# Cross-attention and a block-quantized feed-forward layer on eight cores: two subtractions on GpSimd, and another order of loads and programs

### What is the reference?

```python
def block_quant(v, m_bits, bk):             # m_bits 3, bk 32
    vb = v.reshape(*lead, K // bk, bk)
    amax = jnp.max(jnp.abs(vb), axis=-1, keepdims=True)
    e = jnp.floor(jnp.log2(jnp.maximum(amax, tiny)))
    scale = jnp.exp2(e - m_bits)
    return (jnp.round(vb / scale) * scale).reshape(v.shape)

def lowprec_linear(x, w, b):
    return jnp.einsum('bsk,nk->bsn', block_quant(x), block_quant(w)) + b

# x (4, 2048, 512), ctx (4, 77, 512), mask (4, 2048, 77), w_fc (2048, 512), w_proj (512, 2048)
def xattn(query, key_value, mask):
    q, k, v = query @ Wq.T + bq, key_value @ Wk.T + bk, key_value @ Wv.T + bv
    attn = softmax(where(mask == 0, -inf, q @ k.T / sqrt(512)))
    return (attn @ v) @ Wo.T + bo

x = x + xattn(layernorm(x), ctx, mask)
x = x + lowprec_linear(gelu(lowprec_linear(layernorm(x), w_fc, b_fc)), w_proj, b_proj)
```

### Which lines change?

GpSimd, not VectorE, does the subtraction of `wp` 1 and 3, `q_raw` has two slots, `wfc` 3 is quantized before `wp` 0, the loads are issued in another order, each engine's list is reordered, and the early idle products of TensorE (`warm`) come in ten groups (42 products) where there were seven (36). The constants `HALVED` and `FLIPPED_X` and the branches for them do no work on either side. The scratch rows that `square_rows` writes in the second layer norm move to the space of `kT`. The lists of ScalarE and of TensorE's second half are reordered alike and cut here.

```diff
@@ -32,7 +32,7 @@
 TURNS = HALF // P
 W_RING = 3
 Q_RING = 2
-RAW_RING = 1
+RAW_RING = 2
 H_RING = 2
 HQT_RING = 3
 HID_RING = 4
...
 
 
 QUANT = [
-    ("wfc", 0), ("wfc", 1), ("wfc", 2), ("wp", 0), ("wfc", 3), ("x", 0), ("wp", 1), ("x", 1), ("wp", 2),
+    ("wfc", 0), ("wfc", 1), ("wfc", 2), ("wfc", 3), ("wp", 0), ("x", 0), ("wp", 1), ("x", 1), ("wp", 2),
     ("wp", 3), ("x", 2), ("x", 3),
 ]
 PLACE = {job: i for i, job in enumerate(QUANT)}
...
 FLIPPED_W = [('wp', 0), ('wp', 1), ('wp', 2), ('wp', 3)]
-ON_POOL = []
+FLIPPED_X = []
+ON_POOL = [('wp', 1), ('wp', 3)]
...
@@ SyncE @@
+            load_part(0)
+            load_part(1)
+            load("wv")
+            load_part(2)
+            load_part(3)
+            load_rows(0)
             load("ctx")
+            load("wk")
+            load("bias")
             load("columns")
-            load("bias")
-            load_part(0)
-            load("wk")
-            load_rows(0)
-            for n in range(1, 4):
-                load_part(n)
-            load("wv")
-            load("bo")
             load_weights(1)
             load("wq")
             load_weights(2)
             load_weights(3)
+            load_rows(1)
             load("wo")
-            load_rows(1)
-            load_weights(4)
+            load("bo")
+            for n in range(4, 7):
+                load_weights(n)
             load("bfc")
-            load_weights(5)
             flip_weights(0)
-            load_weights(6)
             load_weights(7)
             flip_weights(1)
+            flip(0)
             flip_weights(2)
-            flip(0)
             flip_weights(3)
-            for n in range(1, 5):
+            flip(1)
+            flip(2)
+            store(0)
+            store(1)
+            for n in range(3, 6):
                 flip(n)
-            for n in range(0, 3):
-                store(n)
-            flip(5)
+            store(2)
             flip(6)
             for n in range(3, 8):
                 store(n)
...
@@ GpSimd @@
             prepare()
+            w_scale("wfc", 0)
             rest_of_bias(0)
-            for n in range(0, 3):
-                w_scale("wfc", n)
+            w_scale("wfc", 1)
+            w_scale("wfc", 2)
             rstd_1(0)
             mask_bias(0)
+            alive(0)
             rest_of_bias(1)
-            alive(0)
+            w_scale("wfc", 3)
+            mask_bias(1)
+            negate(1, 0)
             w_scale("wp", 0)
-            negate(1, 0)
-            w_scale("wfc", 3)
             root(1, 0)
             negate(1, 1)
-            mask_bias(1)
+            root(1, 1)
             rstd_1(1)
-            root(1, 1)
             w_scale("wp", 1)
             alive(1)
+            pool_sub("wp", 1)
             w_scale("wp", 2)
+            w_scale("wp", 3)
+            negate(1, 2)
             h_scales(0)
-            negate(1, 2)
-            w_scale("wp", 3)
             root(1, 2)
+            pool_sub("wp", 3)
             negate(1, 3)
             h_scales(1)
             root(1, 3)
...
@@ TensorE @@
                 if HC // KC in quarters:
                     mm.then_inc(proj_done, 1)
 
-            job("k", 0)
             warm(2)
             warm(2)
-            job("k", 1)
+            warm(2)
+            warm(2)
+            warm(2)
             warm(24)
+            job("xT0", 0)
+            warm(2)
+            warm(2)
             job("v", 0)
-            job("k", 2)
-            job("k", 3)
             warm(2)
-            job("xT0", 0)
+            for n in range(0, 4):
+                job("k", n)
+            job("xT0", 1)
+            job("v", 1)
+            job("xT0", 2)
+            warm(2)
             turn("wfc", 0, 0)
-            job("v", 1)
-            warm(2)
+            job("key_bias", 0)
+            job("keys", 0)
+            turn("wfc", 0, 1)
+            job("xT0", 3)
+            turn("wfc", 1, 0)
+            job("key_mean", 0)
             job("v", 2)
             warm(2)
-            job("xT0", 1)
-            job("xT0", 2)
-            job("keys", 0)
-            job("xT0", 3)
-            turn("wfc", 0, 1)
-            job("key_mean", 0)
-            warm(2)
-            job("key_bias", 0)
-            turn("wfc", 1, 0)
-            turn("wfc", 1, 1)
-            scores(0, 0)
+            for n in range(0, 4):
+                scores(0, n)
             job("v", 3)
-            for n in range(1, 4):
-                scores(0, n)
-            values()
-            turn("wfc", 2, 0)
-            ready_bank(0, 0)
             job("xT1", 0)
             job("xT1", 1)
+            ready_bank(0, 0)
+            values()
+            turn("wfc", 1, 1)
             probs_turned(0)
+            turn("wfc", 2, 0)
             job("xT1", 2)
+            ready_bank(1, 0)
+            attend(0, 0)
+            attend(0, 1)
             job("xT1", 3)
-            ready_bank(1, 0)
-            for n in range(0, 4):
-                attend(0, n)
+            attend(0, 2)
+            attend(0, 3)
             turn("wfc", 2, 1)
+            scores(1, 0)
             prime()
-            scores(1, 0)
+            turn("wfc", 3, 0)
...
@@ VectorE @@
             prepare()
             ln1_bn(0, 0)
             quant_max("wfc", 0)
+            ln1_bn(0, 1)
+            quant_add("wfc", 0)
+            ln1_bn(0, 2)
             mask_term(0)
-            for n in range(1, 4):
-                ln1_bn(0, n)
-            quant_add("wfc", 0)
-            ln1_aggr(0)
             quant_sub("wfc", 0)
             quant_max("wfc", 1)
+            ln1_bn(0, 3)
+            ln1_aggr(0)
             quant_add("wfc", 1)
             quant_sub("wfc", 1)
             quant_max("wfc", 2)
             centre_keys()
+            quant_max("wfc", 3)
             quant_add("wfc", 2)
-            quant_sub("wfc", 2)
-            quant_max("wp", 0)
             scores_out(0)
             scores_max(0)
+            scores_live(0)
+            mask_term(1)
             ln1_bn(1, 0)
-            scores_live(0)
+            quant_sub("wfc", 2)
+            probs_scale(0)
             values_out()
-            probs_scale(0)
-            quant_max("wfc", 3)
+            quant_add("wfc", 3)
+            ln1_bn(1, 1)
+            quant_max("wp", 0)
+            quant_sub("wfc", 3)
             quant_add("wp", 0)
-            for n in range(1, 4):
-                ln1_bn(1, n)
-            mask_term(1)
-            ln1_aggr(1)
+            ln1_bn(1, 2)
+            ln1_bn(1, 3)
             quant_sub("wp", 0)
-            quant_add("wfc", 3)
-            quant_sub("wfc", 3)
             quant_max("x", 0)
             x_scale(0)
             quant_add("x", 0)
             quant_max("wp", 1)
+            ln1_aggr(1)
             quant_sub("x", 0)
+            quant_max("x", 1)
             scores_out(1)
             scores_max(1)
             scores_live(1)
             quant_add("wp", 1)
-            quant_max("x", 1)
+            probs_scale(1)
             x_scale(1)
-            quant_sub("wp", 1)
-            probs_scale(1)
+            quant_max("wp", 2)
             quant_add("x", 1)
+            quant_max("wp", 3)
             quant_sub("x", 1)
-            quant_max("wp", 2)
             hid_max(0)
             quant_add("wp", 2)
-            quant_sub("wp", 2)
-            quant_max("wp", 3)
             hid_out(0)
             quant_add("wp", 3)
-            quant_sub("wp", 3)
+            quant_sub("wp", 2)
             hid_max(1)
-            hid_out(1)
             quant_max("x", 2)
             x_scale(2)
             quant_add("x", 2)
+            hid_out(1)
             quant_sub("x", 2)
             hid_max(2)
+            hid_max(3)
+            hid_out(2)
             quant_max("x", 3)
-            hid_out(2)
+            hid_out(3)
             x_scale(3)
-            hid_max(3)
             quant_add("x", 3)
             quant_sub("x", 3)
-            hid_out(3)
             hid_max(4)
             hid_out(4)
             hid_max(5)
```

More of the change, by code:

```diff
@@ L86 @@
 JOBS = [
-    ("k", 0), ("k", 1), ("v", 0), ("k", 2), ("k", 3), ("xT0", 0), ("v", 1), ("v", 2), ("xT0", 1), ("xT0", 2),
-    ("keys", 0), ("xT0", 3), ("key_mean", 0), ("key_bias", 0), ("v", 3), ("xT1", 0), ("xT1", 1), ("xT1", 2),
-    ("xT1", 3),
+    ("xT0", 0), ("v", 0), ("k", 0), ("k", 1), ("k", 2), ("k", 3), ("xT0", 1), ("v", 1), ("xT0", 2),
+    ("key_bias", 0), ("keys", 0), ("xT0", 3), ("key_mean", 0), ("v", 2), ("v", 3), ("xT1", 0), ("xT1", 1),
+    ("xT1", 2), ("xT1", 3),
 ]
@@ L237, in xattn_ffn @@
             sem(n) for n in ("q_max", "q_power", "q_scale", "q_added", "q_done", "p_done"))
-        halved = sem("halved")
+        x_flipped = [sem(f"x_flipped{n}") for n in range(len(FLIPPED_X))]
         w_flipped = [sem(f"w_flipped{n}") for n in range(len(FLIPPED_W))]
@@ L268, in val_free @@
                     eng.wait_ge(w_flipped[FLIPPED_W.index((kind, n))], 16)
+                elif kind == "x" and n in FLIPPED_X:
```

(122 more changed lines are left out.)

43 lines of the change are left out of this document (13 added, 30 removed).

### What does the profiler show before the change?

How to read it: one execution, slowest core, us unless ns; L and a number is a source line. 1 busy time by engine, 2 the same in 40 slices (tenths; PEclk the granted TensorE clock), 3 DMA queues, 4 the chain that set the end, 5 groups by cost and what they waited for, 6 DMA issues and landing times.

```text
span 154.2 us, 1923 instructions; the slowest of 8 cores (148.2 to 154.2 us)
## 1 busy us (share of the span) xinstructions
PE 126.6 (82%) x685; PEld 73.9 (48%) x685; DVE 107.5 (70%) x107; ACT 91.2 (59%) x155; POOL 49.9 (32%) x71
## 2 busy tenths in 40 slices
PE   0007999879999969974869959978999999999990
PEld 0005659679995713774234413434445444444540
DVE  4000795577496899599999996789998696696000
ACT  0002404601473798599999998695979968273431
POOL 7000230021323406964702958680223202202000
PEclk9999999985799995697899996999999999999998
DMA  2699999999999900898051077527051748919211
GB/s 43 141 223 291 353 226 294 335 303 241 293 273 376 297 26 1 175 301 203 0 113 29 0 136 142 100 38 145 4 111 33 145 38 229 226 34 251 69 68 68
DMA packets 37510, 24.58 MB, mean 159 GB/s; under 512 B 24878, under 2 KB 33454, under 8 KB 36606
## 3 DMA queue, kind: packets, MB, share of 16 engines
q1 hardware_dynamic: 37502, 24.47, 62.2%
HBM read 16.37 MB, written 2.10 MB: 120 GB/s over the span
## 4 chain that ended last, share of the span: by engine, by line
PE 43%; DVE 20%; DMA 14%; POOL 6%; issue 5%; ACT 5%; SPq 4%; DVEq 0%; POOLq 0%
DMA x<-in_WqN 14%; PE attn_ps L1052 10%; PE fc_ps L1012 9%; PE proj_ps L1052 8%; DVE q_raw L1227 4%; PE fc_ps L904 3%; DVE q_top L1196 3%; DVE q_val L1239 3%; PE turn_ps L867 3%; DVE q_top L1178 2%; DVE h_top L1244 2%; PE attn_ps L936 2%; PE fc_ps L916 2%; PE proj_ps L924 2%; POOL rstd L473 2%
## 5 line engine op out<-in xcount | busy, mean ns | idle before, releaser
L1012 PE MATMUL fc_ps<-wfcT,xqT 128*128 128x512 bf16 x128 | 32.3, 400 | 2.5 <-ACT fc_ps L705 1.8
L1253 DVE SCALAR_TENSOR_TENSOR h_val<-hid,h_val 128x2048 bf16<-128x2048 f32 (+1 forms) x9 | 18.4, 2053 | 7.6 <-POOL h_val L437 7.6
L1012 PEld LDWEIGHTS fc_ps<-wfcT,xqT 128*128 128x128 bf16 x128 | 12.7, 101 | 20.4 <-issue 6.1
L721 ACT ACTIVATE hid<-fc_ps 128x1024 f32<-128x1024 f32 x16 | 16.2, 1022 | 7.8 <-PE fc_ps L1012 7.6
L1227 DVE SCALAR_TENSOR_TENSOR q_raw<-w_in,q_mid 128x2048 bf16<-128x2048 f32 x8 | 18.3, 2286 | 2.5 <-POOL q_mid L406 2.5
L1244 DVE TENSOR_REDUCE h_top<-hid 128x64 f32<-128x2048 f32 x8 | 18.2, 2278 | 0.0
L1196 DVE TENSOR_REDUCE q_top<-w_in 128x64 f32<-128x2048 f32 x7 | 15.9, 2278 | 2.8 <-DMA w_in<-in_w_fc 2.8
L1052 PE MATMUL proj_ps<-wpT,hqT 128*128 128x512 bf16 x68 | 16.5, 379 | 0.0
L705 ACT ACTIVATE fc_ps<-bfc 128x1024 f32<-128x1024 f32 x16 | 16.2, 1023 | 0.2
L435 POOL TENSOR_SCALAR h_pow<-h_top 128x64 f32<-128x64 int16 x8 | 6.3, 791 | 30.6 <-DVE h_top L1244 30.6
L1052 PE MATMUL attn_ps<-wpT,hqT 128*128 128x512 bf16 x68 | 15.7, 379 | 0.0
(11 more groups left out here) (104 smaller groups left out, 214.7 us busy)
## 6 DMA issues: line engine op xcount, KB each, us to landing
w_in<-in_w_proj SPq DMA_DIRECT2D x16, 256.0 KB, 5.9
w_in<-in_w_fc SPq DMA_DIRECT2D x3, 1024.0 KB, 18.8
xin<-in_x SPq DMA_DIRECT2D x2, 1024.0 KB, 11.3
out<-x SPq DMA_DIRECT2D x8, 256.0 KB, 2.9
w_in<-in_w_fc SPq DMA_DIRECT2D x4, 256.0 KB, 11.8
hid<-in_WkT SPq DMA_DIRECT2D x1, 1024.0 KB, 8.2
x<-in_WvT SPq DMA_DIRECT2D x1, 1024.0 KB, 14.4
x<-in_WqN SPq DMA_DIRECT2D x1, 1024.0 KB, 21.6
```

What stands on the lines that cost most here:

```text
L721: nc.scalar.activation(hid[T % HID_RING][:, u * HALF:(u + 1) * HALF], fc_ps[u][:, :], ACT.Gelu, scale=UNSCALE).then_inc(staged, 1)
L1012: mm = nc.tensor.matmul(fc_ps[u][:, j * E:(j + 1) * E], xqT[:, T, c, :], wfcT[:, c, cols], start=False, stop=(c == KC - 1), skip_group_che ...
L1253: nc.vector.scalar_tensor_tensor(out=h_val[:, n % H_RING, b.start * BLK:b.stop * BLK].rearrange("p (b j) -> p b j", j=BLK), in0=hid[n % HI ...
```

### How long did it take before?

| | |
|---|---|
| median of 3 runs | 155.66 us (154.12 to 155.68) |
| the profiled execution's own time | 156.0 us |
| its span, slowest core (core 3) | 154.2 us; all cores 148.2 to 154.2 us |
| busy, TensorE / VectorE / ScalarE / GpSimd | 126.6 / 107.5 / 91.2 / 49.9 us |
| TensorE busy, 60 to 72 us, 72 to 84, 84 to 96 | 9.14, 10.13, 10.20 us of 12 |
| TensorE's granted clock in these | 0.78, 0.88, 0.86 of full |
| VectorE busy in these | 10.01, 11.72, 10.81 us of 12 |
| TensorE busy, 108 to 144 us | 36.0 us of 36 |

### What did the forecast say?

VectorE's finish of the third row quantization was taken to set the time. At most 4.9 us saved there, less a 2.7 us wait on GpSimd's second subtraction, gave 2.2 us net: 153.5 us, range 149.8 to 156.8.

### Faster or slower?

Run time went up by 3.3%.

The changed kernel takes 160.5 us (median of 4 runs, 159.88 to 160.74) beside 155.67 us for the kernel before (4 runs, 154.12 to 156.37): ratio 1.033, 95% interval 1.023 to 1.043. It is slower, by some 5 us. The forecast was 153.5 us.

What follows compares the result with a forecast made beforehand.

Steps and rivals of the forecast that it cites:

- only order: TensorE's last 44 us, after the third row quantization: the change there was said to alter order, not time.
- has about 10 us of VectorE work to hide behind: GpSimd's first subtraction, estimated at 7 to 8 us, was said to be covered by other VectorE work.
- the way to the other side: Strongest case for slower: GpSimd holds VectorE up too, over 4 us per subtraction, late transposes stop block sums; 158 us.
- The two waits on GpSimd for scales: VectorE's waits of 1.14 and 1.29 us could vanish through scales computed ahead and row work put before the second rounding.
- 4.9 us of saving: On VectorE, at most: two subtractions less, 2.44 us, plus the two waits for scales, 1.14 and 1.29 us.
- The added idle products fall into the loading time, which costs nothing.: TensorE's early part: more idle products during the loads were said to add no time.
- The new load order moves little: Early loads: keys and scores perhaps half a microsecond earlier, which the later Wo can take back.
- The second subtraction makes VectorE wait 2.7 us again: Ahead of the hidden tile's scales (1.1 us) on GpSimd, with only some 6 us of other VectorE work: 2.7 us lost.
- A subtraction on GpSimd is 4.6 us, 7 to 8 us beside VectorE: Size for 2048 elements: four times a 1.16 us float32 operation of 512, longer beside VectorE's two-input operation.
- The time is set by when VectorE finishes: Third row quantization: its end on VectorE releases TensorE, which then works without a gap to the last output.

### Why was the prediction wrong?

The kernel became 3.3% slower (1.023 to 1.043) where 1.4% faster was forecast: 160.5 us measured, 153.5 forecast, and 149.8 to 156.8 given as the range. The main cause is the part of the change that lies behind the first group's attention. With the loads and every list up to there put back into the old order, and all behind it as changed, the kernel still took 1.035 of the time before (1.030 to 1.041). Two things make that up. VectorE stalls on GpSimd's first subtraction, 3.50 us for an operation of 0.15. With the subtraction held until that operation was through, 1.035 fell to 1.020. The other 2.0 points are the new order behind the attention.

In the early part two errors cancel, by luck and not by forecast. TensorE starts cold, which costs 3.2 points: with 24 idle products put into its two early waits, and the first subtraction held in both kernels, the ratio fell from 1.025 to 0.993. The rest of the new early part, with its order of loads, gives 2.7 of them back (0.993 against 1.020 with the old early part). So the cold start is the largest single price, and with the subtraction held, filling those waits makes the kernel 0.7% faster than the one before. But the early part as it was changed has no clear cost against the old one: 1.025 against 1.020 with the subtraction held, 1.033 against 1.035 without.

The forecast said that VectorE ends the third row quantization 2.2 us earlier and that the rest is only order. It ended 4.4 us later, in the median of the cores, and TensorE took 1.9 us longer from there to its last product. The steps:

- *GpSimd's first subtraction "has about 10 us of VectorE work to hide behind".* This is the step that failed first. The forecast took the slowed GpSimd operations for a one-way effect and gave the other direction only as the way to the other side, at 158 us. In the changed kernel the subtraction began 0.15 us ahead of a small VectorE operation on TensorE's path and held it for 3.50 us. Without that stall the ratio fell from 1.033 to 1.025 (intervals overlap), and where the early part was in the old order from 1.035 to 1.020 (they do not). The Trainium skill, "SBUF — State Buffer", section "Who interferes with whom", states this: a VectorE instruction with two inputs in SBUF, or in a mode that uses both of its ports, and a GpSimd one that reads SBUF exclude each other for the whole instruction, and the one issued first wins. The traces agree in both directions: 3.50 us for VectorE's small operation, 3.02 us for GpSimd's.
- *The two waits on GpSimd for scales, 1.14 and 1.29 us, "can go too".* They did not. The wait ahead of the fourth weight block went, but one of 1.07 to 1.38 us came ahead of the first hidden tile's rounding, and the one ahead of the second is still 1.07 us on seven of the eight cores. So 2.4 of the 4.9 us of saving were not there.
- *Of TensorE's last 44 us the change makes "only order".* The order counts. Eight products that TensorE made ahead of the turn of the third block of rows stand behind it now, and from there to its last product it takes 45.8 us at the full clock and not 44.1. Three of the eight cores take 47.5. They had waited 2.06 us for that turn, and the clock fell (0.68 granted on core 0 from 108 to 112 us, where core 3, which had waited 0.59 us, has 1.00).
- *"The added idle products fall into the loading time, which costs nothing."* Wrong by itself, and it carried the largest size, 3.2 points. Their number was not the trouble but their place. Before, they stood between the jobs, and the clock was 1.00 on the slowest core from 12 to 28 us; after, they were over at 12.6 us, TensorE waited 2.25 and 3.71 us, its granted clock was 0.55 and 0.59 in the two stretches of 8 us from 20 to 36 us (the 1.2 GHz level for most of them), and 32 key products took 7.11 us where 3.80 is the time at the full clock.
- *"The new load order moves little", half a microsecond.* Also wrong by itself. Wq landed 3 us earlier (28.5 us on one slowest core, 31.8 on the other), and a warm TensorE turned it into keys at 28.3 us instead of 30.1. But the key products wait for the bias columns, which came at 21.4 us, and cold as it was TensorE began the keys at 32.9.
- *The second subtraction makes VectorE wait 2.7 us again.* It was 1.07 us, less than the 1.29 before, since the third row quantization was put ahead of that wait. Where only the subtractions were moved and the order stayed, the wait was 4.79 us, and the kernel stood at 1.055.
- *A subtraction on GpSimd is 4.6 us, 7 to 8 us beside VectorE.* It took 3.64 us, both times. The estimate from float32 was too high; once begun, the subtraction was not slowed, it was VectorE that stood.
- *"The time is set by when VectorE finishes" the third row quantization.* This held as far as it goes: TensorE turned those rows 0.06 us behind VectorE on seven of eight cores, before and after. But the finish does not depend on VectorE's work alone. Taking 2.44 us off that engine gained nothing: with the subtractions on GpSimd and held out of the way the ratio was 1.025, and with both back on VectorE 1.025 too.

What stays open: which swaps make up the 2.0% (1.2 to 2.7) of the later order. The traces put 1.7 us into the eight products, and they show the second hidden tile's rounding, 2.29 us, put ahead of VectorE's last step; no run moved either alone. The fill of the early waits was not tried without holding the subtraction.

### What carries over to other kernels?

Idle products are worth their place, not their number: they belong in the waits directly ahead of real products, and when loads are reordered they have to be placed anew; read the granted clock of each stretch after every such change. Moving an operation from VectorE to GpSimd is not free for VectorE: look which small operation stands beside it, and start the long GpSimd instruction behind what is on the path. Before an engine waits for another, give it all the work that does not need that wait; what stands behind is paid in full. When two kernels are compared at a station, make sure that the same work lies ahead of it in both. And a new early part that looks neutral can hide a loss and a gain of the same size: only a run that takes one of them away shows it.

### What did the runs show of the hardware?

- GpSimd's subtraction of 128x2048 bf16 took 3.64 us, VectorE's 1.22 us.
- While it ran, VectorE's operations with two inputs were held to its end (3.50 us for 4 elements where 0.15 is usual, 2.58 us for 1.22), and so was a bitwise operation of VectorE with one input, 64 elements of int16 (3.54 us for 0.20). A reduction of 128x2048 float32 in the same place kept its 2.28 us.
- The low clock outlasted the waits by far: on the slowest core TensorE was busy for 6.55 and then 8.00 us of two stretches of 8, at granted clocks of 0.55 and 0.59, behind waits of 2.25 and 3.71 us.
